# Turned activations, their splits and the gate's coefficients in two buffers each, in the third and fourth feed-forward layers

## The diff under test

- x turned for the next group goes straight into one of two buffers in phase 5 (`xcur`, chosen by the group's parity), and ACT's copy, the whole stage `split` for phase 5, and PE's wait for it are gone. The logits and the products read the same buffer.
- `xhi` and `xlo` have two buffers each in phase 7, and `split` stands behind the tenth of the sixteen expert stages instead of behind the last. ACT's wait for the last product `ex` is dropped.
- The coefficients have two buffers (`coefs`), so the stage `coef` (a copy between two drains on DVE) is gone. A semaphore tells ACT that the aside sum has been read.

```diff
@@ -172,7 +172,7 @@
...
             if following in GATES:
-                ahead.setdefault(6, []).append(("split",))
+                ahead.setdefault(6, []).extend([("split",)] * (following != 5))
                 ahead[7] = [("ln", k, 1) for k in range(3)]
...
@@ -257,17 +257,18 @@
...
     turn, lg, ln = turned(following)[0:2], [("lg",)], [("ln", k) for k in range(3)]
-    gates, split = gate(following), [("split",)]
+    gates, split = gate(following), [("split",)] * (following != 5)
     if part == "last":
...
     if phase == 5:
-        return ([("coef",), ("u",)] + turn + [("tt",)] + ln[0:2] + lg + ln[2:3] + [("bl", 0), ("bl", 1)] + gates + split)
+        return [("u",)] + turn + [("tt",)] + ln[0:2] + lg + ln[2:3] + [("bl", 0), ("bl", 1)] + gates
     ex = [("exs" if e % 2 else "ex", e, half) for e in range(E3) for half in range(2)]
-    extra = {2: [("gt",)], 1: turn, 3: lg, 4: gates[0:1], 5: gates[1:2], 6: gates[2:3], 8: ln[0:1], 10: ln[1:2], 12: ln[2:3]}
-    order = [("coef",)]
+    extra = {2: [("gt",)], 1: turn, 3: lg, 4: gates[0:1], 5: gates[1:2], 6: gates[2:3], 8: ln[0:1], 9: split, 10: ln[1:2],
+             12: ln[2:3]}
+    order = []
     for n, e in enumerate(ex):
         order += [e] + extra.get(n, [])
-    return order + split + [("be", 0), ("be", 1), ("side",)]
+    return order + [("be", 0), ("be", 1), ("side",)]
...
@@ -502,9 +503,11 @@
...
-        xcur = work_q[:, 1024:2048].rearrange("p (k n) -> p k n", k=KT)
-        xhi = rounded["work_q"][:, 1024:2048].rearrange("p (k n) -> p k n", k=KT)
-        xlo = rounded["work_v"][:, 3072:4096].rearrange("p (k n) -> p k n", k=KT)
+        xcur = [z.rearrange("p (k n) -> p k n", k=KT) for z in (work_q[:, 1024:2048], region["prob"][:, 0:1024])]
+
+        xhi, xlo = ([z.rearrange("p (k n) -> p k n", k=KT) for z in pair_] for pair_ in
+                    ((rounded["work_q"][:, 1024:2048], rounded["prob"][:, 0:1024]),
+                     (rounded["work_v"][:, 3072:4096], rounded["prob"][:, 1024:2048])))
...
@@ -606,12 +609,11 @@
...
         gmx = sb("gmx", [P, GB, GR0])
-        coef = sb("coef", [P, GB, NE0])
+        coefs = sb("coefs", [P, 2, GB, NE0])
...
         coef_rows = nc.dram_tensor("coef_rows", (NG, E0, GT), F32, kind="Internal").ap()
-        coef_next = sb("coef_next", [P, GB, NE0])
         cmp = junk[:, :, :].rearrange("p b (i j) -> p b i j", i=E0)
...
@@ -642,7 +644,7 @@
...
         tail_rstd, tail_affine = sem("tail_rstd"), sem("tail_affine")
-        side_ready = sem("side_ready")
+        side_ready, side_read = sem("side_ready"), sem("side_read")
         gate_ready, coef_out = sem("gate_ready"), sem("coef_out")
...
@@ -681,6 +683,14 @@
...
             return st.i * NE0 + e
+
+        def split_of(st):
+
+            return (st.following // 7) * NG + st.next
+
+        def ahead_of(st, whole):
+
+            return whole[st.next % 2 if st.following == 7 else 0]
...
@@ -993,8 +1003,6 @@
...
                     pe.wait_ge(x_split, (ph // 7) * NG + st.i + 1)
-                if ph == 5:
-                    pe.wait_ge(x_hi, GATED[5] * NG + st.i + 1)
                 if ph == 7:
...
@@ -1223,9 +1231,10 @@
...
                             pe.wait_ge(small_in, 16 * 7)
+                        turned_x = xcur[st.next % 2] if st.following == 5 else xnT
                         for b in range(GB):
                             mm = product(bank[:, b * ne:(b + 1) * ne],
-                                         [(xnT[:, kt, b * P:(b + 1) * P], w[:, kt, :]) for kt in range(KT)])
+                                         [(turned_x[:, kt, b * P:(b + 1) * P], w[:, kt, :]) for kt in range(KT)])
                         mm.then_inc(d_full, st.d_inc(*key))
...
@@ -1234,7 +1243,7 @@
...
                             pe.wait_ge(w_split, e + 1)
-                        mm = product3(bank[:, :], [((w13_hi[e][:, j, kt, :], w13_lo[:, e, j, kt, :]), (xhi[:, kt, :], xlo[:, kt, :]))
+                        mm = product3(bank[:, :], [((w13_hi[e][:, j, kt, :], w13_lo[:, e, j, kt, :]), (xhi[0][:, kt, :], xlo[0][:, kt, :]))
                                                    for kt in range(KT)])
...
@@ -1260,7 +1269,7 @@
...
                         for b in range(GB):
-                            mm = pe.transpose(bank[0:E0, b * P:(b + 1) * P], coef_next[:, b, 0:E0], ident[:, :])
+                            mm = pe.transpose(bank[0:E0, b * P:(b + 1) * P], coefs[:, st.next % 2, b, 0:E0], ident[:, :])
                         mm.then_inc(a_full, st.a_inc(*key))
...
@@ -1337,7 +1346,7 @@
...
                         for b in range(GB):
-                            mm = product(bank[:, b * P:(b + 1) * P], [(xcur[:, kt, b * P:(b + 1) * P], late3["lu2"][:, kt, :])
+                            mm = product(bank[:, b * P:(b + 1) * P], [(xcur[st.i % 2][:, kt, b * P:(b + 1) * P], late3["lu2"][:, kt, :])
                                                                      for kt in range(KT)])
...
@@ -1355,7 +1364,7 @@
...
                             mm = product(bank[:, b * D:(b + 1) * D],
-                                         [(xcur[:, kt, n:n + P], late3["wb2"][:, kt, :]) for kt in range(KT)]
+                                         [(xcur[st.i % 2][:, kt, n:n + P], late3["wb2"][:, kt, :]) for kt in range(KT)]
                                          + [(lowT[:, n:n + P], late["lv2"])])
...
@@ -1365,7 +1374,7 @@
...
                             mm = product3(bank[:, b * D:(b + 1) * D],
-                                          [((xhi[:, kt, n], xlo[:, kt, n]), [w[:, kt, e, :] for w in we3_parts])
+                                          [((xhi[st.i % 2][:, kt, n], xlo[st.i % 2][:, kt, n]), [w[:, kt, e, :] for w in we3_parts])
                                            for kt in range(KT)])
...
@@ -1376,7 +1385,7 @@
...
                         for b in range(GB):
-                            mm = pe.transpose(bank[0:E3, b * P:(b + 1) * P], coef[:, b, 0:E3], ident[:, :])
+                            mm = pe.transpose(bank[0:E3, b * P:(b + 1) * P], coefs[:, st.i % 2, b, 0:E3], ident[:, :])
                         mm.then_inc(a_full, st.a_inc(*key))
...
@@ -1405,7 +1414,8 @@
...
                     if stage == "xt":
-                        ins = act.activation(xnT[:, at[0], :], bank[:, :], ACT.Copy)
+                        dst = xcur[st.next % 2] if st.following == 5 else xnT
+                        ins = act.activation(dst[:, at[0], :], bank[:, :], ACT.Copy)
                     elif stage in ("xqt", "cqt", "oqt"):
...
@@ -1514,10 +1524,8 @@
...
-                        if ph in (5, 7):
-                            act.wait_ge(d_full, st.d(*(("bl", 1) if ph == 5 else ("ex", E3 - 2, 1))) + 1)
                         act.wait_ge(a_done, st.a("xt", 1, 1) + 1)
-                        act.activation(xcur if st.following == 5 else xhi, xnT[:, :, :], ACT.Copy).then_inc(x_hi, 1)
+                        act.activation(ahead_of(st, xhi), xnT[:, :, :], ACT.Copy).then_inc(x_hi, 1)
                     elif stage == "hi":
...
@@ -1541,13 +1549,14 @@
...
                             act.wait_ge(coef_ready, st.i + 1)
+                            wait(act, side_read, st.i)
                         if e > 3:
...
                             ins = act.activation(dst[:, b, :], bank[:, b * D:(b + 1) * D], ACT.Copy,
-                                                 scale=coef[:, 2 * half + b, e:e + 1])
+                                                 scale=coefs[:, st.i % 2, 2 * half + b, e:e + 1])
                     elif stage == "gt":
...
@@ -1778,7 +1787,6 @@
...
-                        dve.tensor_copy(coef_next[:, :, E0:NE0], tg[:, 4:5].unsqueeze(1).to_broadcast([P, GB, NE0 - E0]))
                         dve.drain()
...
@@ -1813,13 +1821,6 @@
...
                         ins.then_inc(d_done, st.d_inc(*key))
-                    elif stage == "coef":
-
-                        dve.drain()
-                        ins = dve.tensor_copy(coef[:, :, :], coef_next[:, :, :])
-                        if ph == 7:
-                            ins.then_inc(coef_ready, 1)
-                        dve.drain()
                     elif stage == "lg":
...
@@ -1831,7 +1832,7 @@
...
                         ne = {1: E0, 5: E2, 7: E3}[st.following]
-                        s, c = sco[:, :, 0:ne], coef_next[:, :, 0:ne]
+                        s, c = sco[:, :, 0:ne], coefs[:, st.next % 2, :, 0:ne]
                         by_token = sm[:, :].unsqueeze(2).to_broadcast([P, GB, ne])
...
@@ -1878,11 +1879,11 @@
...
                             dve.drain()
-                            tt(c, c, by_token, ALU.mult)
-                    elif stage == "split" and st.following != 5:
-
-                        dve.wait_ge(x_hi, gated(st) + 1)
-                        tt(xlo, xnT[:, :, :], xhi.bitcast(F32), ALU.subtract).then_inc(x_split, 1)
+                            tt(c, c, by_token, ALU.mult).then_inc(coef_ready, 1)
+                    elif stage == "split":
+
```

(8 more changed lines are left out.)

## The program it belongs to

```python
def _L2_ffn_ref(x, weight, gate_w, lora_U, lora_V):          # phase 5
    scaling = 1.0 / lora_U.shape[1]
    xt = x.reshape(-1, D_in)
    gate = jax.nn.softmax(xt @ gate_w.T, axis=-1)            # 8 experts
    base = xt @ weight.T
    t = jnp.einsum('nh,erh->ner', xt, lora_U)                # rank 16 each
    lora = jnp.einsum('ne,eor,ner->no', gate, lora_V, t)
    return (base + scaling * lora).reshape(B, S, -1)

def _L3_ffn_ref(hidden_states, Wg, We, be):                  # phase 7
    x = hidden_states.reshape(T, H)
    probs = jax.nn.softmax(x @ Wg, axis=-1)                  # 8 experts
    top_vals, top_idx = jax.lax.top_k(probs, 2)
    gates = top_vals / jnp.sum(top_vals, axis=-1, keepdims=True)
    expert_out = jnp.einsum('th,ehd->etd', x, We) + be[:, None, :]
    sel = expert_out[top_idx, tok, :]
    return jnp.sum(gates[..., None] * sel, axis=1).reshape(B, S, H)

# in the model
x = x + jnp.tanh(g_ffn[2]) * _L2_ffn_ref(_layernorm(x, axis=-1), ...)
x = x + jnp.tanh(g_ffn[3]) * _L3_ffn_ref(_layernorm(x, axis=-1), ...)
```

## Baseline

| what | value |
|---|---|
| time, median of 3 | 1518.9 us (1518.18 to 1523.03) |
| the profiled execution: time / span | 1521.27 us / 1519.6 us |
| PE / DVE / ACT / POOL busy | 88% / 60% / 38% / 31% of the span |
| chain that ended last | PE 60%, DVE 15%, issue 11%, ACT 5%, POOLq 4%, POOL 3% |
| mean granted clock of PE | 0.923 |

### Its profile

How to read it: one execution, slowest core, us unless ns; L and a number is a source line. 1 busy time by engine, 2 the same in 40 slices (tenths; PEclk the granted TensorE clock), 3 DMA queues, 4 the chain that set the end, 5 groups by cost and what they waited for, 6 DMA issues and landing times.

```text
span 1519.6 us, 28792 instructions
## 1 busy us (share of the span) xinstructions
PE 1331.2 (88%) x11554; PEld 1118.1 (74%) x11554; DVE 907.8 (60%) x2028; ACT 584.2 (38%) x1064; POOL 469.2 (31%) x549
## 2 busy tenths in 40 slices
PE   5899999999698999999786786689988799988997
PEld 4677787877587888888665563468877677767997
DVE  5864728366567675766467756855656355544774
ACT  3261534426343233332365441135552265542232
POOL 0260524417374323333334443201110221110332
PEclk9999999999898999999788877799998899996998
DMA  5100000010310212121500000000000000000000
GB/s 201 56 2 1 15 1 15 2 58 33 112 56 31 82 42 79 48 71 42 174 2 2 2 2 1 0 2 30 16 16 1 1 16 16 16 2 1 15 15 28
DMA packets 20452, 49.47 MB, mean 33 GB/s; under 512 B 4760, under 2 KB 11680, under 8 KB 19040
## 3 DMA queue, kind: packets, MB, share of 16 engines
q1 hardware_dynamic: 20320, 47.64, 9.1%
HBM read 45.40 MB, written 2.23 MB: 31 GB/s over the span
## 4 chain that ended last, share of the span: by engine, by line
PE 60%; DVE 15%; issue 11%; ACT 5%; POOLq 4%; POOL 3%; DVEq 2%; DMA 0%; ACTq 0%
PE d_bank L974 12%; PE a_bank L974 9%; PE s_pair L974 9%; PE t_pair L974 4%; PE t_pair L1138 3%; PE t_pair L1254 2%; PE s_pair L1254 2%; PE s_pair L1094 2%; PE d_bank L1094 2%; POOLq L932 2%; PE s_pair L1130 2%; PE a_bank L1185 2%; DVE xn L1715 2%; PE t_pair L1170 1%; PE t_pair L1157 1%
## 5 line engine op out<-in xcount | busy, mean ns | idle before, releaser
L1792 DVE TENSOR_REDUCE cmxs<-s_pair 128x8 f32<-128x1024 f32 x96 | 117.1, 1220 | 70.4 <-PE s_pair L1130 69.3
L1138 PE MATMUL t_pair<-work_q,work_k 32*128 32x128 f32 x1536 | 151.6, 315 | 0.0
L1130 PE MATMUL s_pair<-work_k,work_q 32*128 32x256 f32 x768 | 115.8, 421 | 31.7 <-DVE cmxs L1792 15.8
L1138 PEld LDWEIGHTS t_pair<-work_q,work_k 32*128 32x128 f32 x1536 | 127.3, 203 | 2.3
L846 POOL TENSOR_TENSOR work_k_r<-work_k,work_k_r 128x512 fp32r<-128x512 f32 x56 | 73.8, 1317 | 155.9 <-ACT work_k_r L1525 155.9
L1130 PEld LDWEIGHTS s_pair<-work_k,work_q 32*128 32x128 f32 x768 | 75.3, 200 | 47.4 <-DVE cmxs L1792 23.1
L825 POOL TENSOR_TENSOR rstds<-nv,minus_half 128x4 f32<-128x4 f32 x30 | 32.6, 1086 | 249.6 <-DVE nv L1699 249.5
L875 POOL TENSOR_TENSOR prob<-prob,rden 128x512 f32<-128x512 f32 x64 | 66.5, 1040 | 97.0 <-DVE rden L1809 96.4
L1525 ACT ACTIVATE work_k_r<-work_k 128x512 fp32r<-128x512 f32 x56 | 35.4, 632 | 144.1 <-DVE work_k L1902 125.1
L1135 PE MATMUL t_pair<-c_hi 12*128 12x128 bf16 x768 | 89.0, 228 | 2.0 <-ACT c_hi L1449 1.8
L910 POOL TENSOR_TENSOR c_hi<-cmxs,ones 128x16 bf16<-128x16 f32 x48 | 10.8, 225 | 218.3 <-DVE cmxs L1792 218.0
(11 more groups left out here) (548 smaller groups left out, 4262.6 us busy)
## 6 DMA issues: line engine op xcount, KB each, us to landing
x_hi<-coef_rows SPq DMA_DIRECT2D x16, 512.0 KB, 3.6
c_hi<-coef_rows SPq DMA_DIRECT2D x16, 512.0 KB, 3.8
ctxT<-in_ctxT SPq DMA_DIRECT2D x12, 512.0 KB, 3.5
w_ffn<-in_w SPq DMA_DIRECT2D x3, 1024.0 KB, 7.0
w_ffn<-in_w SPq DMA_DIRECT2D x1, 2304.0 KB, 8.4
work_v<-in_ctx SPq DMA_DIRECT2D x4, 512.0 KB, 3.8
w_ffn<-in_we SPq DMA_DIRECT2D x1, 2048.0 KB
out<-x SPq DMA_DIRECT2D x4, 512.0 KB, 3.1
```

What stands on the lines that cost most here:

```text
L1130: mm_s = pe.matmul(s_pair[:, e, f * 256:(f + 1) * 256].rearrange("p (e k) -> p e k", e=2), qT[strip(r), f, seq], kTm[strip(r), f, :, seq], ...
L1138: mm_t = pe.matmul(t_pair[:, e, m * P:(m + 1) * P], kTm[strip(r), f, m % 2, seq_t], qT[strip(r), f, seq_t], start=False, stop=True)
L1792: dve.tensor_reduce(cmxs[:, j // 2 % 2, 2 * (j % 2):2 * (j % 2) + 2, :], s_pair[:, :, :].rearrange("p e (m k) -> p e m k", m=4), AX.X, ALU.max
```

## A guess before measuring

The prediction took what releases TensorE where two groups meet as the bound. It summed 3.4 us (third layer) and 0.8 us (fourth) to 4.2 us, so 1518.9 - 4.2 = 1514.7 us, range 1509.5 to 1517.5.

## On the chip

Faster: a run takes 0.79% less time than it did.

The changed kernel takes 1508.4 us (median of 4, 1507.0 to 1511.9) against 1520.5 us (median of 4) of the kernel before on the same chips: ratio 0.9921, 95% interval 0.990 to 0.994, so 9 to 15 us less. The profiled executions have spans of 1509.4 and 1519.6 us.

What follows compares the result with a forecast made beforehand.

Steps and rivals of the forecast that it cites:

- TensorE's three waits for the copy, 3.4 us, would go whole: Third layer, where groups meet: TensorE's three idle times for ACT's copy vanish and coefficients are ready in time; 3.4 us gained.
- the clock outside the layer: Granted clock of 0.50 behind the boundary was to stay, as TensorE's idle and small bias products stay; nothing counted.
- moving the fourth layer's split gives nothing: Fourth layer: the split ahead of the normalisation delays the last expert add by its own length; the wait keeps its length.
- plus 0.8 us for that layer: Fourth layer: 0.4 us gained at each of two boundaries, the split running undisturbed in about 1.2 us instead of 1.60.
- the slow side: Fourth layer: normalisation beside POOL's adds takes 3.44 us, not 2.33, twice; with clock 5 to 6 us lost, 1521 us; chance 0.07.
- low end of 1509.5 us: Fourth layer: if idle shrinks enough for the clock to hold, each of three boundaries gives up to 2.6 us more.

## Afterwards

### Why the prediction was right in direction and too small

**Main cause.** The kernel became 12 us faster, some 11 of them because ACT's copy no longer holds up TensorE at the start of a group in the third feed-forward layer. With that copy and its wait put back alone, all else changed, it took 1519.0 us, 0.9993 of the time before; the changed kernel takes 0.9921. The waits themselves were 3.4 us. Cut at the same events, the traces show 4.35 us less in that layer and 3.0 us less in the first stretch of the attention layer behind it, where TensorE's clock was low before. The cost belongs to the three waits together: with the copy made but waited for at only one or two of the three meetings of groups (a meeting is where one group ends and the next begins), the kernel took 0.9933 and 0.9941 of the time before.

**Right: TensorE's three waits for the copy, 3.4 us, would go whole.** They went, and the coefficients were ready in time: a meeting that cost 1.15 us of waiting costs none. In traces with equally long low clock in the layer it takes 45.94 us with no wait, 47.25 with one, 48.76 with two and 50.29 with three, so 1.3 to 1.5 us each, a little more than the 1.15 us of idle time. That makes 4.35 us, against 3.4 in the sum.

**Missed: the clock outside the layer.** The sum counted waits only and let the clock stand as it was, apart from the fourth layer. But the 257 TensorE instructions between the first two turns of the attention layer took 31.76 us at a mean granted clock of 0.89 before and 28.76 us at 1.00 after; on the way into the last layer 25.50 us at 0.54 became 23.25 at 0.62. This is the step that failed: a term put at nothing. 5.3 us of the 10.2 between the two traces stand in code that the change does not touch. The clock has two levels in these traces, a granted 0.50 (1.2 GHz) and 1.00 (2.4 GHz); the means lie between. The Trainium skill, "TensorE: Matmul & The Clock Gate", section "Part 1: The HAM clock gate", tells of these two levels, chosen by how busy the engine has been lately; the trace agrees on the levels, and how they are chosen does not come out of these runs.

What brings the low clock was only half found. It is tied to the wait: with all three waits the stretch takes 31.8 us (three traces), with the last alone 30.6 us (one trace), with the first two or none 28.7 to 28.8 us (four traces). It is neither the copy as such, which was still made in the run with 28.75 us, nor TensorE's pause at the meeting: with eight more products in it the pause was 0.26 us instead of 1.15, the stretch took 31.76 us, and the kernel 0.9991 of the time before. What else the wait changes is the time from one meeting to the next, 12.2 us instead of 10.8, and when each piece of work falls; which of these the clock follows stays open. The 2.25 us on the way into the last layer are not tied to the waits: that part takes 25.5 us in the kernel before and with the copy back, but 23.9 us in the one with the pauses filled, which is no faster in all, and 22.6 and 22.8 us with one and two waits, less than the 23.25 with none. So of some 11 us that go with the three waits, the traces place 7.2 to 7.4 in the layer and the stretch behind it; where the rest lies is not shown. The gain by the medians (12.2 us) is 2 us above that between the two traces; the changed kernel's profiled execution, 1511.9 us, was the slowest of its four.

**Right: moving the fourth layer's split gives nothing.** The forecast was that the split, put in ahead of the normalisation on a DVE without slack, pushes back the last expert add, whose bank TensorE needs, by as much as it saves. After the change the waits where groups meet are 2.5, 2.2 and 2.8 us in place of 2.6, 1.6 and 2.3. With the split put back at the end of the group the kernel took 1506.4 us, 0.9917 of the time before, not told apart from the 0.9921 of the changed one. With the split ahead of the logits, where DVE waits 4.95 us for TensorE, the waits fell from 7.5 to 0.7 us in all, the layer took 114.5 us instead of 124.6 in the traces, and the kernel 1503.4 us instead of 1508.4 by the medians. Double buffers allowed that place; the change chose another.

**Missed in size: plus 0.8 us for that layer.** The forecast took 0.4 us at two meetings for a split that runs undisturbed, and named a loss on the other side as unlikely: the normalisation moved onto POOL's adds, 5 to 6 us in all with the clock. The split did shrink, 1.60 to 1.21 us, and the normalisation behind it did move onto those adds: its four instructions took 3.30 us instead of 2.33 at the second and third meetings (at the first they had taken 3.44 us already). These are two adds of POOL in the changed kernel and the first two of the four instructions of DVE:

```profile
1439.68 1.27 POOL L844 TENSOR_TENSOR work_k<-work_k 128x512 f32<-128x512 f32 x1 [0.16 <-issue]
1439.87 1.23 DVE L1724 TENSOR_SCALAR xn<-x,mv,rstds 128x256 f32<-128x256 f32 x1
...
1441.02 1.50 DVE L1724 TENSOR_SCALAR xn<-x,mv,rstds 128x256 f32<-128x256 f32 x1
...
1441.11 1.26 POOL L844 TENSOR_TENSOR work_k<-work_k 128x512 f32<-128x512 f32 x1 [0.16 <-issue]
```

Each of the two ends 0.15 us after the add beside it, at 1441.10 and 1442.52 us; the two that follow them meet no add and take 0.40 us each. The waits at the three meetings grew from 6.5 to 7.5 us, and the layer went from 123.2 to 124.6 us: 1.4 lost where 0.8 gained was forecast, and not the 5 to 6 of the slow side. The Trainium skill, "Trainium Architecture — The Big Picture", section "What this means for kernel authors", says that of the engines' ways into SBUF only those of DVE and GpSimd contend, by an exclusive lock. The trace agrees: the four take 1.38 us where POOL is idle, and in all six cases of the changed kernel's last layer the instruction that meets an add ends 0.15 us after it, held back to its end as by a lock.

**The range.** Its low end of 1509.5 us counted a clock that recovers, but only behind the meetings of the fourth layer, where it did not (0.92 before and after), since TensorE's idle time there did not shrink. It also took 2.6 us for each of the three meetings, while behind the second and third the low stretch in the trace before is 3.4 us long, of which half is 1.7. With the split ahead of the logits it shrank, and the mean clock of the layer rose to 0.95. The median came out 1 us below that low end.

### What to carry to other kernels

A short wait taken off TensorE may give back more than its own length: here three waits of 1.15 us were worth some 11 us together, and the last one or the first two alone little more than themselves. So price the wait by its length, list the granted clock behind it as far as the first stretch of the next layer, and widen the range on the fast side by what the low stretches there cost (3.0 us here for 6.8 us of low clock). That the low clock goes with the wait is no rule: filling the pause with products left it where it was. Before moving work on an engine to hide it, follow that engine from its last idle time to what the next stage needs from it; if there is no idle time between, the wait only changes its name, and the place for the work is ahead of that chain. A move on DVE also moves what runs beside POOL, and one microsecond was lost in that way here at two of the three meetings.

### What the runs showed of the hardware

- The low clock behind the third feed-forward layer follows the schedule of that layer and not TensorE's pause alone: the first stretch of the next layer takes 31.76, 31.76 and 31.82 us in three kernels with the three waits, and 28.73 to 28.76 us in four with none or the first two, although one of the first three had its pauses filled to 0.26 us.
- Four instructions of DVE (TENSOR_SCALAR, 128x256 fp32) took 1.38 us with POOL idle, 2.33 us with an add of POOL beside the last of them, and 3.29 to 3.44 us with two adds beside them. One alone takes 0.40 us; each one that was held back by an add of POOL (128x512 fp32, 1.27 us) ended 0.15 us after the add.
